# Splitting the two mixed expert tiles into high and low parts

**Profiler page.** How to read it: one execution, slowest core, us unless ns; L and a number is a source line. 1 busy time by engine, 2 the same in 40 slices (tenths; PEclk the granted TensorE clock), 3 DMA queues, 4 the chain that set the end, 5 groups by cost and what they waited for, 6 DMA issues and landing times.

```text
span 1129.5 us, 23706 instructions
## 1 busy us (share of the span) xinstructions
PE 1085.9 (96%) x7935; PEld 863.1 (76%) x7935; DVE 787.3 (70%) x2227; ACT 723.1 (64%) x1573; POOL 232.1 (21%) x255
## 2 busy tenths in 40 slices
PE   3899999999999999999999999999589999999998
PEld 3677777777777777777777777776389999999997
DVE  1566667666676666766667777777668888888887
ACT  1465665656656566565665656656468888888885
POOL 2122222222222222222222222222300000000000
PEclk9999999999999999999999999999889999999999
DMA  9760616062415332451426051000001111111111
GB/s 180 144 108 6 108 26 92 11 103 46 73 33 85 63 52 48 71 84 30 74 45 105 14 91 24 10 11 10 24 11 43 49 44 43 43 43 43 43 43 46
DMA packets 114622, 62.77 MB, mean 56 GB/s; under 512 B 90939, under 2 KB 114264, under 8 KB 114520
## 3 DMA queue, kind: packets, MB, share of 16 engines
q1 hardware_dynamic: 114232, 60.98, 29.9%
q10 hardware_dynamic: 288, 0.46, 0.2%
HBM read 48.58 MB, written 12.85 MB: 54 GB/s over the span
## 4 chain that ended last, share of the span: by engine, by line
PE 93%; DVE 3%; SPq 1%; DMA 1%; ACT 1%; POOL 0%; issue 0%; DVEq 0%; ACTq 0%
PE bank L784 14%; PE bank L694 12%; PE bank L742 12%; PE bank L696 11%; PE bank L695 11%; PE bank L795 8%; PE bank L814 7%; PE bank L731 6%; PE bank L911 4%; PE bank L802 4%; PE bank L754 2%; PE bank L925 1%; SPq L288 1%; PE bank L759 1%; DMA xbuf<-in_x 1%; DVE newt L975 0%
## 5 line engine op out<-in xcount | busy, mean ns | idle before, releaser
L467 POOL TENSOR_TENSOR sm<-sm,smax 128x512 f32<-128x512 f32 x98 | 102.1, 1042 | 536.7 <-DVE smax L1018 536.7
L552 ACT ACTIVATE vw<-bank 128x512 f32<-128x512 f32 x196 | 115.2, 588 | 147.5 <-PE bank L784 147.5
L784 PE MATMUL bank<-vo,zT 128*64 128x512 f32 x784 | 185.1, 592 | 0.4 <-ACT vw L552 0.4
L560 ACT ACTIVATE kq<-bank 128x512 f32<-128x512 f32 x196 | 117.3, 599 | 105.8 <-PE bank L696 94.4
L645 ACT ACTIVATE g<-bank,b_col 128x392 f32<-128x392 f32 x256 | 150.5, 588 | 53.6 <-PE bank L696 44.2
L1015 DVE TENSOR_TENSOR sm<-bank,mask 128x512 f32<-128x512 f32 x98 | 67.4, 688 | 146.3 <-PE bank L795 146.2
L742 PE MATMUL bank<-twT,xT 128*128 128x128 f32 x1176 | 150.7, 278 | 0.3 <-ACT xT L545 0.3
L1191 DVE TENSOR_TENSOR g_lo<-g,g_hi 128x392 fp32r<-128x392 f32 x192 | 108.6, 566 | 54.1 <-ACT g_hi L653 51.4
L742 PEld LDWEIGHTS bank<-twT,xT 128*128 128x128 f32 x1176 | 139.4, 192 | 2.1 <-ACT xT L545 0.5
L814 PEld LDWEIGHTS bank<-vw,pT 128*64 128x64 f32 x1568 | 92.2, 137 | 55.0 <-issue 54.4
L694 PE MATMUL bank<-zT_hi,qk_hi 128*128 128x256 f32 x392 | 120.5, 307 | 1.4 <-DVE zT_lo L1066 1.4
(11 more groups left out here) (135 smaller groups left out, 2137.2 us busy)
## 6 DMA issues: line engine op xcount, KB each, us to landing
xbuf<-in_x SPq DMA_DIRECT2D x84, 448.0 KB, 9.9
h_dram<-h SPq DMA_DIRECT2D x98, 64.0 KB, 2.1
h_in<-h_dram SPq DMA_DIRECT2D x64, 98.0 KB
out<-o_sb SPq DMA_DIRECT2D x64, 98.0 KB
w_raw<-in_L_ffn_W SPq DMA_DIRECT2D x2, 511.5 KB
w_raw<-in_L_ffn_W SPq DMA_DIRECT2D x2, 448.0 KB
tw_raw<-in_L_tok_w ACTq DMA_DIRECT2D x1, 384.0 KB, 3.8
wq_raw<-in_L_attn_Wq SPq DMA_DIRECT2D x1, 256.0 KB, 4.4
```

Source lines behind the costliest of these rows:

```text
L552: act.activation(vw[:, e, a, :, :], wide[a][:, :].rearrange("p (t f) -> p t f", f=D), ACT.Copy).then_inc(vw_done, 1)
L560: act.activation(kq[:, 2 * i:2 * i + 2, :, :], wide[i % 2][:, :].rearrange("p (h a t) -> p h a t", a=2, t=P), ACT.Copy).then_inc(kq_done, 1)
L784: mm = pe.matmul(wide[a][q * IMAGES:(q + 1) * IMAGES, :], lhs, vo[:, q, :, :], start=True, stop=True)
```

**Timings so far.**

| | before |
|---|---|
| time, median of 3 (lowest to highest) | 1131.76 us (1130.44 to 1133.33) |
| profiled execution, its span | 1131.19 us, 1129.5 us |
| busy over the span: PE, DVE, ACT | 96%, 70%, 64% |
| busy in 850 to 1100 us (expert stage): PE, DVE, ACT | 250.00, 206.11, 205.42 of 250.00 us |
| pairs of images in that window | 27, so 9.26 us each |
| granted TensorE clock in that window | 1.00 |

**Computes.**

```python
def ffn(x, router_w, W1, b1, W2, b2):        # x: (64 images, 196 places, 128)
    probs = softmax(x.mean(axis=1) @ router_w.T)
    topk_vals, topk_idx = top_k(probs, 2)
    topk_vals = topk_vals / topk_vals.sum(axis=-1, keepdims=True)
    ew = einsum('bk,bke->be', topk_vals, pw[topk_idx])
    h = gelu(einsum('bsd,edf->ebsf', x, W1) + b1[:, None, None, :])   # 6 experts, 341 rows each
    out_e = einsum('ebsf,efd->ebsd', h, W2) + b2[:, None, None, :]
    return einsum('be,ebsd->bsd', ew, out_e)
```

**Patch.** Tiles 6 and 7 are treated as the others. `weigh` still writes `g_mix` on VectorE. ScalarE then copies it to `g_hi` (`take_mix_hi`): for tile 6 right behind the GELU of tile 7, for tile 7 behind the GELU of tile 0 of the next pair and the split of an input. VectorE subtracts (`take_mix_lo`) behind `weigh` of tile 7, and before `take_lo` of tile 0 of the next pair. TensorE takes both tiles down by `mm3`. `HT` is 8 and `tiles` is 8 here.

```diff
--- before.py
+++ after.py
@@ -271,6 +271,7 @@
         zp_hi_done, zp_ready = sem("zp_hi_done"), sem("zp_ready")
         up_ready, gelu_done, act_hi, dve_hi, g_ready, down_done = \
             sem("up_ready"), sem("gelu_done"), sem("act_hi"), sem("dve_hi"), sem("g_ready"), sem("down_done")
+        mix_ready, mix_hi = sem("mix_ready"), sem("mix_hi")
         late_hi, late_lo = sem("late_hi"), sem("late_lo")
         late_vec, late_known, ewp_ready = sem("late_vec"), sem("late_known"), sem("ewp_ready")
         y_begun, y_added, o_ready, o_done = sem("y_begun"), sem("y_added"), sem("o_ready"), sem("o_done")
@@ -652,6 +653,12 @@
                         act.wait_ge(down_done, j.count(tiles, s - 3))
                     act.activation(g_hi[:, b, :], g[:, b, :], ACT.Copy).then_inc(act_hi, 1)
 
+                def take_mix_hi(j, s):
+                    b = ring(j, s, halves, 4)
+                    act.wait_ge(mix_ready, j.count(2 * halves, s // HT * 2 + s % 2 + 1))
+                    act.wait_ge(down_done, j.count(tiles, s - 3))
+                    act.activation(g_hi[:, b, :], g_mix[:, s % 2, :], ACT.Copy).then_inc(mix_hi, 1)
+
                 def split_z(j):
 
                     until(act, up_ready, j.count(tiles, -tiles))
@@ -678,8 +685,16 @@
                             split_z(j.plus(1))
                         if (s - 1) % HT in ACT_HI and s > 0:
                             take_hi(j, s - 1)
+                        if s % HT == 0 and s > 0:
+                            take_mix_hi(j, s - 1)
+                        elif s == 0 and not j.first():
+                            take_mix_hi(j.plus(-1), tiles - 1)
+                        if s % HT == 7:
+                            take_mix_hi(j, s - 1)
                         if s == 7:
                             begin_y(j)
+                    if j.last():
+                        take_mix_hi(j, tiles - 1)
                 if halves == 2:
                     act.activation(w1_hi[:, 1, :], w1_raw[:, 1, :], ACT.Copy).then_inc(late_hi, 1)
                     act.activation(w2_hi[:, HT:FT, :], w2_raw[:, HT:FT, :], ACT.Copy).then_inc(late_hi, 1)
@@ -907,12 +922,8 @@
                         acc_free(j, s)
                     pe.wait_ge(g_ready, j.count(tiles, s + 1))
                     t, b = tile_of(s), ring(j, s, halves, 4)
-                    if mixed(s):
-                        mm = pe.matmul(acc(s)[:, 0:PT], w2_raw[:, t, :], g_mix[:, s % 2, :],
-                                       start=s % 2 == 0, stop=s % 2 == 1)
-                    else:
-                        mm = mm3(acc(s)[:, 0:PT], w2_hi[:, t, :], w2_lo[:, t, :], g_hi[:, b, :], g_lo[:, b, :],
-                                 s % 2 == 0, s % 2 == 1)
+                    mm = mm3(acc(s)[:, 0:PT], w2_hi[:, t, :], w2_lo[:, t, :], g_hi[:, b, :], g_lo[:, b, :],
+                             s % 2 == 0, s % 2 == 1)
                     mm.then_inc(down_done, 1)
 
                 def turn_y(j):
@@ -1203,7 +1214,13 @@
                         t = slice(b * PLACES, (b + 1) * PLACES)
                         mul = dve.tensor_scalar(g_mix[:, s % 2, t], g[:, k, t], ewp[:, j.k % 2, slot_of(s), b:b + 1],
                                                 None, ALU.mult)
-                    mul.then_inc(g_ready, 1)
+                    mul.then_inc(mix_ready, 1)
+
+                def take_mix_lo(j, s):
+                    b = ring(j, s, halves, 4)
+                    dve.wait_ge(mix_hi, j.count(2 * halves, s // HT * 2 + s % 2 + 1))
+                    dve.tensor_tensor(g_lo[:, b, :], g_mix[:, s % 2, :], g_hi[:, b, :].bitcast(F32),
+                                      ALU.subtract).then_inc(g_ready, 1)
 
                 def add_y(j, group):
 
@@ -1234,15 +1251,22 @@
                                 add_y(j, group)
                             elif group <= 0 and group + 4 * halves < 4 * halves and not j.first():
                                 add_y(j.plus(-1), group + 4 * halves)
+                        if s % HT == 0 and s > 0:
+                            take_mix_lo(j, s - 1)
+                        elif s == 0 and not j.first():
+                            take_mix_lo(j.plus(-1), tiles - 1)
                         if mixed(s):
                             weigh(j, s)
                         else:
                             take_lo(j, s)
+                        if s % HT == 7:
+                            take_mix_lo(j, s - 1)
                         if s == 1 and not j.last():
                             split_z(j.plus(1))
                         if s == 7 and not j.first():
                             add_h1(j.plus(-1))
                     if j.last():
+                        take_mix_lo(j, tiles - 1)
                         for group in range(4 * halves - 3, 4 * halves):
                             add_y(j, group)
                         add_h1(j)
```

**Outcome.** New time over old: 1.0177, so slower.

The changed kernel takes 1151.86 us (median; 1150.46 to 1153.13), against 1131.76 us before: ratio 1.0177, 95% interval 1.0163 to 1.0191. It is 20 us slower. The profiled execution spans 1151.3 us.

What follows compares the result with a forecast made beforehand. The prediction took a ring of waits between ScalarE (5.4 us) and VectorE (about 5.5 us) as the bound: 10.9 us a pair against 9.26, 1.6 us more for 31 to 32 pairs, about 50 us, so 1181 us, range 1160 to 1193.

Steps and rivals of the forecast that it cites:

- the ring: In the expert stage, ScalarE and VectorE wait for each other in a loop of 10.9 us a pair, against 9.26 before.
- TensorE saves 0.24 us a pair, 8 us in all: Mixed tiles 6 and 7 on TensorE: three passes cost 0.54 us instead of 0.66 each, 8 us over 32 pairs.
- The saving is hidden because TensorE then waits: In the expert stage TensorE would need 9.0 us a pair, but waits because the ring takes 10.9.
- The ring exists, and it is slower than TensorE: ScalarE's copy of tile 6 waits for VectorE's weighing; the loop takes 10.9 us a pair, TensorE would need 9.0.
- The other way it could go: Weighing of tile 6 runs ahead of ScalarE, stage keeps TensorE's 9.0 us, 1124 us; chance of faster 0.09.
- VectorE's half takes 5.5 us: VectorE works without a pause from the low part of tile 1 to its weighing of tile 6, about 5.5 us.
- ScalarE's half takes 5.4 us: From the end of tile 6's weighing, ScalarE runs copies, GELUs and the start of y through tile 1's copy: 5.4 us.
- So 10.9 us a turn, 50 us in all, 1181 us: The ring costs 1.6 us more than 9.26 a pair, for 31 to 32 pairs about 50 us, giving 1181 us.
- ScalarE alone stands near 9.0 us a pair, with no slack: ScalarE, by its starts, would need near 9.0 us a pair, leaving no slack to hide the ring.

**Why the prediction was right on the ring and wrong on its length.**

The main cause of the measured 20 us: splitting tile 6, the first of the two mixed tiles, closes a ring of waits over two engines that work in order. ScalarE's copy of tile 6 waits for VectorE's weighing; behind that copy ScalarE must do the start of y, a GELU, two copies, a GELU, a copy, a GELU and the high part of tile 1; VectorE waits for this last one before its unbroken row up to the next weighing. One turn takes 9.86 us and serves one pair of images, where TensorE had set 9.26 us. Moving the start of y (0.80 us) out of the ring, with the same work, brought the kernel from 1151.86 to 1128.14 us and the turn to 9.06 us. This is shown, and so are both sides of it: one more copy in the ring cost 13.5 us (1165.32 us), the same copy outside it next to nothing (1152.90 us).

Point by point:

- **TensorE saves 0.24 us a pair, 8 us in all.** Right. With the three passes alone, and no split, the kernel took 1123.39 us, 9.1 us less than the kernel before in the same measurement (1132.45 us).
- **The saving is hidden because TensorE then waits.** Right. With the split kept and the plain f32 matmuls put back it took 1151.64 us, the same as the changed kernel.
- **The ring exists, and it is slower than TensorE.** Right: the trace after has the two engines' rows in the order that was forecast, with no wait for another engine inside.
- **The other way it could go: the weighing of tile 6 runs ahead of ScalarE, and the time is 1124 us.** It did not: ScalarE waited 1.1 us for the weighing in each of 24 pairs.
- **VectorE's half takes 5.5 us.** 5.38 us. The rest is in the output's add of the mixed tiles, whose next instruction, the low part of tile 4, starts 0.47 us behind it after and 0.58 before (1008.05 and 1008.63), where ScalarE's copy of that tile's high part had ended only at 1008.51.
- **ScalarE's half takes 5.4 us.** This is the step that failed: it took 4.48 us. Of the 0.9 us too much the four copies made about 0.66 and the start of y 0.23. The forecast read each cost as the distance between starts in the kernel before: 0.59 us from a copy to the GELU behind it and 1.03 from the start of y to the next GELU. In the kernel after they are 0.42 (0.44 from the first copy) and 0.80. The distances before were not ScalarE's: it kept step with TensorE, whose six passes of 0.18 us bring one tile each 1.07 us. The record of the copy, 0.52 us, ended 0.07 us ahead of the next start, and so small a gap was printed as no idle time. Two records that follow each other without a wait overlap instead, here by 0.09 to 0.14 us (a copy of 0.53 us, the next start 0.42 behind). The trace of the kernel before had such a pair, in the first tiles of the stage, where ScalarE was behind TensorE (start us, us, instruction):

```profile
830.83 0.52 ACT L653 ACTIVATE g_hi<-g 128x392 fp32r<-128x392 f32 x1
831.25 1.29 ACT L645 ACTIVATE g<-bank,b_col 128x392 f32<-128x392 f32 x2
```

  The copies just ahead of it, at 828.89 and 829.87, still have the next start 0.49 and 0.48 us behind, with an overlap of 0.03 and 0.04 us. TensorE's three passes of 0.33 us (the granted clock was 0.50 in 826 to 829 us, the level of 1.2 GHz) brought one tile each 0.98 us there, so a small overlap can hide a wait too.

- **So 10.9 us a turn, 50 us in all, 1181 us.** The turn is 9.86 us. The excess over 9.26 is a small difference of two large numbers: 1.0 us too much in the ring, a tenth of it, turned a loss of 0.6 us a pair into 1.6, and 20 us into 50.
- **ScalarE alone stands near 9.0 us a pair, with no slack.** Wrong for the same reason. By distances without a wait it is, as an estimate from the rows after, 8 x 0.47 for the GELUs, 7 x 0.42 for the copies and 0.80 for the start of y, 7.5 us. That is why one more copy outside the ring cost nothing.

The Trainium skill, in the page "ScalarE: Activation LUTs" (section "What ACT_TABLE_LOAD costs"), states that back-to-back ACTIVATEs overlap by about 93 ns. The traces agree: a copy's record of 0.53 us with 0.42 to the next start, a GELU's of 0.58 with 0.47, both 0.11 us. Taken off the copy's record of 0.52 us before, it gives about 0.43 us as an estimate, close to the measured 0.42 and far from the 0.59 that went into the sum.

What stays open: with the start of y moved the kernel took 1128.14 us, with the passes alone 1123.39 us. Their profiled executions span 1126.0 and 1122.9 us. From the first start of y to the last, 31 turns, they take 280.9 and 278.8 us, so 2.1 us lie in the turns (mostly 9.06 against 9.00 to 9.02 us). Behind the last start of y come 9.6 and 8.1 us: 1.5 us more, where the two subtractions of the last pair stand ahead of VectorE's last adds. The rest of the difference between the medians was not traced to a cause.

**What to carry to other kernels.**

When a change lets an engine wait for a second one that already waits for the first, write down the loop and add up one turn; compare that with the period of the busiest engine, as busy shares will not show it (ScalarE and VectorE were at 81% and 88% here). Take the terms from places where the instructions follow each other with the records overlapping in full (about 0.1 us here); a distance between starts that fits another engine's rhythm, with the record ending 0.07 us short of the next start or overlapping it by only 0.03, is that engine's time. And before giving up such a change, move out of the loop what does not belong to it: here the start of y and the copy of tile 6 changed places, and a loss of 20 us became a gain of 4.

**What the runs showed of the hardware.**

A gap of 0.07 or 0.12 us between the end of a ScalarE record and the next start was a wait here, although no idle time is printed for it: without a wait the next record starts 0.09 to 0.14 us before the end of the one ahead. For a copy of 128 x 392 this makes 0.42 us against the 0.59 seen when TensorE paced it; for the two halves of the start of y 0.80 against 1.03.

The granted clock stayed at 1.00 in 850 to 1100 us though TensorE now waited in every pair, so the 0.60 us a turn, measured there, hold no part from the clock.
